# Attention with a gated FFN on eight cores: start-up order of x, weights and constants, 1/std on Pool, rows of x further ahead at the output

## The chip, the cores and the metric

The program runs on the 8 cores of one Trainium2 chip. Each core computes 1024 of the 8192 rows of the sequence, and no core talks to another. The metric is the device time of the slowest core, in microseconds (us), as a median of several runs; smaller is better. A core has TensorE (PE, matrix products), VectorE (DVE), ScalarE (ACT), Pool (GpSimd) and SyncE (SP, which here only issues DMAs). All DMAs of a core, whichever engine issues them, run on the same 16 DMA engines.

## The reference

For a sequence x of 8192 rows and 2048 features, after a layer norm without weights:

```python
xn = _layernorm(x, axis=-1)                  # (x - mean) / sqrt(var + 1e-5)
q, k, v = (proj(Wq), proj(Wk), proj(Wv))     # 16 heads of 128
scores = 30 * tanh((q @ k.T / sqrt(128)) / 30)
allowed = (j <= i) & (i - j < 1024)          # causal, window of 1024
attn = softmax(where(allowed, scores, min)) @ v
s = attn @ Wo.T
bw = where(w >= 0, 1, -1) * mean(abs(w), axis=1, keepdims=True)
g = silu(xn @ bw.T + bias)
y = x + s * g
```

## The kernel before

A core needs its own 1024 rows and the 1024 before them (the halo), a slab of 16 tiles of 128 rows: tiles 0 to 7 of the slab are the halo, 8 to 15 its own rows.

**Preparation.** For each tile, SP loads x into one of six buffers (`xbuf`, line 151; tile t waits until tile t - 6 has been normalized). DVE makes mean and variance (`bn_stats` and `bn_aggr`, lines 513 to 518). ACT makes 1/std by a logarithm and an exponential (`rstd`, lines 439 and 441), in its program between evictions. Pool makes minus mean times 1/std (line 202) and the normalized bfloat16 tile `xn_tm` (line 207, four buffers). PE transposes it by 16 products with the identity into PSUM (line 290), and ACT evicts it in two halves to the feature-major `xn_fm` (line 446).

**Projections of a pair of heads.** The 16 heads are done as 8 pairs. A pair has 20 projection tiles, numbered T: 8 V tiles (line 308, 32 products each), 8 K tiles (line 298) and 4 Q tiles (line 317), 16 products each, into two PSUM banks in turn. In pair 0, V and K tiles are mixed with the transposes: four tiles of x are transposed, then T = 0 to 15 go by blocks of 512 rows (V, V, K, K), the transposes of one x tile behind each of T = 0 to 11, and the four Q tiles come last. From pair 1 on, the scores and the values of the pair before run between the projection tiles.

**Weights.** Pool issues the loads, 1 MB each in the SBUF (f32 in HBM, cast on the way, line 198), into a ring of five. Their places in Pool's program, between normalizations, set when they start: Wv of pair 0 behind tile 0, Wk behind tile 2, Wq behind tile 8.

**End.** After pair 7 come the 32 FFN tiles (line 414), whose gates are kept, and 32 output tiles n (line 427). For each, DVE multiplies with the gate (line 646, which frees the PSUM bank) and adds the rows of x (`xr`, line 651) into one of four `out_st` buffers; SP loads `xr` (line 185, ring of four) and stores y (line 191). In SP's program the load for n = 3 stands behind the store of n = 0, and so on. The last Wo loads are issued by Pool behind tiles n = -1, 7 and 15.

Of the kernel before, what the change touches and what calls it, by code (L numbers as in the profile page):

```python
# [24 lines left out]
NW = 5  # L25
VP = 130

SEMS = (
    "const_ld", "x_st", "x_mv", "x_rstd", "x_nmr", "xn_done", "xtr_mm", "xev",
    "ones_set", "proj_mm", "ev_act", "ev_dve", "s_mm", "tanh_done", "exp_done", "mask_done",  # L30
    "pv_mm", "rc_done", "norm_done", "o_tr", "abs_row", "abs_sum", "diag_set", "sgn_done", "bias_half", "u_done",
    "th_done", "z_done", "out_done", "x_log",
)
SEM_RINGS = {"x_ld": NXB, "w_ld": NW, "bias_ld": 4, "nat_ld": 1, "xr_ld": 4, "y_st": 4}


def build_nc():
# [31 lines left out]
    nat = nc.alloc_sbuf_tensor("nat", [128, 1024], F32)  # L69
    asum = nc.alloc_sbuf_tensor("asum", [128, 2, 16], F32)  # L70
# [15 lines left out]
    xr = nc.alloc_sbuf_tensor_at("xr", [128, 4, 512], F32, offset=at(k_fm[1]))  # L86
# [22 lines left out]
    def T_out(n):  # L109
        return 196 + n  # L110

# [34 lines left out]

    def prog_sync(e):
        for t in range(16):
            if t >= NXB:
                e.wait_ge(S["xn_done"], t - NXB + 1)  # L150
            e.dma_start(out=xbuf[t % NXB][:], in_=xs[t * 128:(t + 1) * 128, :]).then_inc(R["x_ld"][t % NXB], 16)
# [28 lines left out]
        for n in range(32 + 2):  # L180
            if n < 32:
                ob, tc = n // 8, n % 8
                if n >= 4:
                    e.wait_ge(S["out_done"], n - 3)
                e.dma_start(out=xr[:, n % 4], in_=xs[1024 + tc * 128:1024 + tc * 128 + 128,
                                                    ob * 512:ob * 512 + 512]).then_inc(R["xr_ld"][n % 4], 16)
            if n >= 2:
                m = n - 2
                ob, tc = m // 8, m % 8
                e.wait_ge(S["out_done"], m + 1)  # L190
                e.dma_start(out=y[tc * 128:tc * 128 + 128, ob * 512:ob * 512 + 512],
                            in_=out_st[:, m % 4]).then_inc(R["y_st"][m % 4], 16)
# [3 lines left out]
    def prog_gpsimd(e):  # L196
        def load(n, src):
            e.dma_start(out=w_tile(n), in_=src.rearrange("p a b -> p (a b)")).then_inc(R["w_ld"][n % NW], 16)

        for t in range(16):  # L200
            e.wait_ge(S["x_rstd"], t + 1)
# [3 lines left out]
            if t >= NXT:  # L205
                e.wait_ge(S["xtr_mm"], t - NXT + 1)
            e.tensor_scalar(xn_tm[:, t % NXT], xbuf[t % NXB][:], mv[:, t, 3:4], mv[:, t, 4:5],  # L207
                            ALU.mult, ALU.add).then_inc(S["xn_done"], 1)
            if t == 0:
                load(w_v(0), wv[0])  # L210
            if t == 2:
                load(w_k(0), wk[0])
            if t == 8:
                load(w_q(0), wq[0])
            if t == 13:
                load(w_k(1), wk[1])
            if t == 15:
                load(w_v(1), wv[1])
        e.wait_ge(S["proj_mm"], 16)
        load(w_q(1), wq[1])  # L220
        load(w_k(2), wk[2])
        e.wait_ge(S["proj_mm"], 20)
# [53 lines left out]
    def prog_tensor(e):  # L276
        e.wait_ge(S["const_ld"], 16 * 4)
# [7 lines left out]
        def x_transpose(t):  # L285
# [3 lines left out]
            for dk in range(16):  # L289
                m = e.transpose(tp(t)[:, dk * 128:dk * 128 + 128],  # L290
                                xn_tm[:, t % NXT, dk * 128:dk * 128 + 128], ident[:])
            m.then_inc(S["xtr_mm"], 1)
# [73 lines left out]
        for t in range(4):  # L366
            x_transpose(t)
        for T in range(20):
            nb, i = T // 4, T % 4
# [4 lines left out]
            if T == 16:  # L374
                e.wait_ge(R["w_ld"][w_q(0) % NW], w_val(w_q(0)))
            if T < 16 and i < 2:
                e.wait_ge(S["xev"], 8 * nb + 4 * i + 4)
                v_tile(0, T, 2 * nb + i)
            elif T < 16:
                k_tile(0, T, i - 2, nb)  # L380
            else:
                q_tile(0, T, (T - 16) % 2, (T - 16) // 2)
            if T < 12:
                x_transpose(4 + T)
        for g in range(1, NG):
            for t in range(20):
# [13 lines left out]
                attention(g - 1, t)  # L400
        for ob in range(4):
# [29 lines left out]
    def prog_scalar(e):  # L431
        e.dma_start(out=ident[:], in_=identh).then_inc(S["const_ld"], 16)
        e.dma_start(out=tri[:], in_=trih).then_inc(S["const_ld"], 16)
# [277 lines left out]
```

## Time and profile before

| | |
|---|---|
| median of 3 runs | 985.83 us (983.09 to 988.07) |
| the profiled execution | 984.67 us |
| its span on the slowest core (core 1) | 983.1 us |
| spans of the eight cores | 972.3 to 983.1 us |
| PE, matmul busy | 931.2 us (95%) |
| DVE, ACT, Pool busy | 36%, 37%, 11% |
| last output tiles of PE, core 1 | 859.5 to 978.5 us |

The profile is one execution; the time of a run includes 1.6 us around the span here. PE is busy nearly throughout, so its pauses are few: most of them lie before 46 us and after 880 us. Times in the trace count from the span's start, on each core by itself.

### The profile page before, as it was taken

To read this page: it belongs to the slowest core of one execution; us is meant where nothing else is said; L and a number is where in the kernel's file an instruction comes from. 1 tells how busy PE (TensorE), PEld (TensorE's weight loads), DVE (VectorE), ACT (ScalarE), POOL (GpSimd) and SP (SyncE) were. 2 spreads that over 40 slices of the span, in tenths; PEclk is the share of its full clock that TensorE was granted. 3 is DMA by queue.
4 is the path that set the end of the run, shared out by engine and by line. 5 is a ranking of instruction groups with operands and counts; after the bars stand their busy time and mean duration, and the time that the engine had idled before them with its cause. 6 is when DMAs were issued, how large, how long until landed. Compare 5 with 4: busy or idle time off the path is not lost.

```text
span 983.1 us, 16333 instructions; the slowest of 8 cores (972.3 to 983.1 us)
## 1 busy us (share of the span) xinstructions
PE 931.2 (95%) x6432; PEld 573.9 (58%) x6432; DVE 351.0 (36%) x749; ACT 361.7 (37%) x406; POOL 108.4 (11%) x112
## 2 busy tenths in 40 slices
PE   0499999999999999999999999999999999998998
PEld 0376546855865785586578558657845554443443
DVE  1772013333233333323233232323336565332443
ACT  0456244424443442444444344444436641100000
POOL 0545100000000000000000000000003335410000
PEclk9999999999999999999999999999999999999899
DMA  8797454161434317033431614342140433489763
GB/s 262 165 296 173 77 102 86 28 116 46 97 71 92 70 34 134 28 92 70 92 71 41 127 29 91 70 92 49 36 100 7 92 53 77 86 176 198 173 199 121
DMA packets 40523, 98.74 MB, mean 100 GB/s; under 512 B 20224, under 2 KB 20480, under 8 KB 33280
## 3 DMA queue, kind: packets, MB, share of 16 engines
q0 software_dynamic: 5760, 41.95, 24.3%
q1 hardware_dynamic: 34112, 55.59, 19.8%
q8 instruction: 52, 0.85, 0.3%
q10 hardware_dynamic: 576, 0.17, 0.1%
q14 instruction: 23, 0.19, 0.1%
HBM read 127.05 MB, written 8.39 MB: 138 GB/s over the span
## 4 chain that ended last, share of the span: by engine, by line
PE 90%; DMA 7%; DVE 1%; issue 1%; ACT 1%; POOL 0%; ACTq 0%; SPq 0%; DVEq 0%; POOLq 0%
PE pr_ps L308 23%; PE pr_ps L298 22%; PE pr_ps L317 11%; PE pr_ps L414 11%; PE pr_ps L427 8%; PE o_ps L352 7%; PE s_ps L337 5%; DMA xr<-xs 3%; DMA vcol_sb<-vcol 2%; DMA wring<-wv 2%; PE s_ps L290 1%; PE s_ps L340 1%; DVE om L646 0%; PE pr_ps L406 0%; DVE stats L513 0%
## 5 line engine op out<-in xcount | busy, mean ns | idle before, releaser
L455 ACT ACTIVATE s_ps<-s_ps 128x1024 f32<-128x1024 f32 x144 | 145.3, 1009 | 344.5 <-PE s_ps L337 205.4
L308 PE MATMUL pr_ps<-wring,xn_fm 128*128 128x256 bf16 x2048 | 236.5, 274 | 4.9 <-DMA wring<-wv 4.9
L298 PE MATMUL pr_ps<-xn_fm,wring 128*128 128x512 bf16 x1024 | 231.3, 379 | 0.0
L308 PEld LDWEIGHTS pr_ps<-wring,xn_fm 128*128 128x128 bf16 x2048 | 200.8, 98 | 35.8 <-issue 5.2
L298 PEld LDWEIGHTS pr_ps<-xn_fm,wring 128*128 128x128 bf16 x1024 | 99.1, 98 | 111.4
L461 ACT ACTIVATE ebuf<-s_ps 128x1024 bf16<-128x1024 f32 x144 | 147.5, 1024 | 21.2 <-ACT s_ps L455 0.9
L427 PE MATMUL pr_ps<-wring,o_fm 128*128 128x512 bf16 x512 | 112.7, 383 | 6.3 <-DVE om L646 6.3
L317 PE MATMUL pr_ps<-xn_fm,wring 128*128 128x512 bf16 x512 | 114.1, 379 | 0.0
L414 PE MATMUL pr_ps<-wring,xn_fm 128*128 128x512 bf16 x512 | 113.6, 379 | 0.1
L582 DVE CAST k_fm<-pr_ps 128x512 bf16<-128x512 f32 x56 | 38.7, 691 | 175.5 <-PE pr_ps L298 175.5
L585 DVE CAST v_aug<-pr_ps 128x512 bf16<-128x512 f32 x56 | 38.7, 691 | 145.3 <-PE pr_ps L308 145.3
L427 PEld LDWEIGHTS pr_ps<-wring,o_fm 128*128 128x128 bf16 x512 | 50.4, 99 | 68.4 <-issue 9.4
L317 PEld LDWEIGHTS pr_ps<-xn_fm,wring 128*128 128x128 bf16 x512 | 49.9, 98 | 58.7
L414 PEld LDWEIGHTS pr_ps<-wring,xn_fm 128*128 128x128 bf16 x512 | 49.8, 98 | 58.0 <-issue 0.3
L337 PE MATMUL s_ps<-q_fm,k_fm 128*128 128x512 bf16 (+3 forms) x288 | 80.7, 343 | 0.0
L352 PEld LDWEIGHTS o_ps<-v_aug,ebuf 128*128 128x128 bf16 x1152 | 67.9, 97 | 7.6 <-issue 1.3
L352 PE MATMUL o_ps<-v_aug,ebuf 128*128 128x129 bf16 x1152 | 70.6, 219 | 0.7 <-DVE ebuf L555 0.7
L290 PE MATMUL s_ps<-ident,xn_tm 128*128 128x128 bf16 x256 | 20.1, 242 | 33.2 <-POOL xn_tm L207 29.7
L513 DVE BATCH_NORM_STATS2 stats<-xbuf 128x6 f32<-128x512 f32 x64 | 39.5, 680 | 18.9 <-DMA xbuf<-xs 18.8
L589 DVE CAST q_fm<-pr_ps 128x512 bf16<-128x512 f32 x28 | 19.4, 691 | 67.1 <-PE pr_ps L317 67.1
L251 POOL TENSOR_TENSOR ubuf<-ubuf,bias_sb 128x512 f32<-128x512 f32 x24 | 36.0, 1498 | 56.8 <-DVE ubuf L632 54.9
L632 DVE TENSOR_TENSOR ubuf<-pr_ps,alpha_b 128x512 f32<-128x512 f32 x32 | 22.1, 690 | 51.9 <-PE pr_ps L414 51.7
(45 smaller groups left out, 439.7 us busy)
## 6 DMA issues: line engine op xcount, KB each, us to landing
xbuf<-xs SPq DMA_DIRECT2D x16, 1024.0 KB, 13.9
nat<-wfr SPq DMA_DIRECT2D x32, 512.0 KB, 5.8
wring<-wv POOLq DMA_DIRECT2D x8, 1024.0 KB, 9.3
wring<-wk POOLq DMA_DIRECT2D x8, 1024.0 KB, 9.1
wring<-wq POOLq DMA_DIRECT2D x8, 1024.0 KB, 9.9
wring<-wf POOLq DMA_DIRECT2D x8, 1024.0 KB, 8.9
wring<-wo POOLq DMA_DIRECT2D x8, 1024.0 KB, 14.2
xr<-xs SPq DMA_DIRECT2D x32, 256.0 KB, 5.5
```

Source lines behind the costliest of these rows:

```text
L298: m = e.matmul(pr_ps[:, T % 2], w[:, dk, oc * 128:oc * 128 + 128], xn_fm[:, dk, nb * 512:nb * 512 + 512], start=(dk == 0), stop=(dk == 15))
L308: m = e.matmul(pr_ps[:, T % 2, c * 256:c * 256 + 256], xn_fm[:, dk, rows:rows + 128], w[:, dk], start=(dk == 0), stop=(dk == 15))
L317: m = e.matmul(pr_ps[:, T % 2], w[:, dk, oc * 128:oc * 128 + 128], xn_fm[:, dk, 1024 + nb * 512:1024 + nb * 512 + 512], start=(dk == 0), s ...
L337: m = e.matmul(bank[:, 0:cut], k_fm[p][:, h, (kc + s) * 128:(kc + s + 1) * 128], q_fm[p][:, h, q0:q0 + cut], start=True, stop=True)
L352: m = e.matmul(o_ps[:, j, 0:129], ebuf[:, 9 * qB + slot_of(c), j * 128:j * 128 + 128], v_aug[p][:, 4 * qB + c, h, 0:129], start=(c == j), ...
L414: m = e.matmul(pr_ps[:, T % 2], xn_fm[:, dk, 1024 + tc * 128:1024 + tc * 128 + 128], w_half(w_f(ob, dk // 8))[:, dk % 8], start=(dk == 0), ...
L427: m = e.matmul(pr_ps[:, T % 2], o_fm[:, dk, tc * 128:tc * 128 + 128], w_half(w_o(ob, dk // 8))[:, dk % 8], start=(dk == 0), stop=(dk == 15))
L455: e.activation(s_ps[:, b:b + 2], s_ps[:, b:b + 2], AF.Tanh, scale=float(SCALE / CAP)).then_inc(S["tanh_done"], 1)
L461: e.activation(ebuf[:, 2 * k:2 * k + 2], s_ps[:, b:b + 2], AF.Exp, scale=float(CAP)).then_inc(S["exp_done"], 1)
L513: m = e.bn_stats(stats[:, t % 2, 6 * c:6 * c + 6], xbuf[t % NXB][:, 512 * c:512 * c + 512])
L582: m = e.tensor_copy(k_fm[p][:, oc, nb * 512:nb * 512 + 512], pr_ps[:, T % 2])
L585: m = e.tensor_copy(v_aug[p][:, 2 * j:2 * j + 2, :, 0:128], pr_ps[:, T % 2].rearrange("p (c h d) -> p c h d", c=2, h=2))
```

## The change

- **Order of x.** Tile t of the slab is now loaded from rows `x_row(t)`: own rows first (t = 0 to 7), the halo behind. Blocks of V and K in pair 0 follow it; the four Q tiles, which need own rows only, come as T = 8 to 11. Two x tiles are transposed ahead of T = 0, two behind it, then one behind each tile up to T = 12. The transposes of a tile release the eviction in halves.
- **1/std.** Pool computes it itself by a power with exponent -0.5 (a tile `mhalf`), in front of its other small operation. ACT has no `rstd` any more.
- **Weights.** Wv of pair 0 is issued by Pool before everything else; Wk, Wq and the two loads of pair 1 each one normalization earlier (for Wk, behind tile 1). Wq of pair 1 and Wk of pair 2 now wait for tile 20 instead of 16.
- **Constants.** Only the identity is loaded at the start, and PE waits for it alone. The other three are loaded from ACT's queue behind the eviction of x tile 8, and DVE's copies of `vcol_sb` come after all statistics.
- **Output.** `xr` has 12 buffers (eight lie in `ebuf`); 12 loads are issued at once and the next ones behind the stores, 12 tiles ahead.

PE's program at the start, before (`L290` are transposes, 16 to an x tile; `L308` V tiles, `L298` K tiles):

```order
L290 MATMUL s_ps<-ident,xn_tm 128x128 x64
L308 MATMUL pr_ps<-wring,xn_fm 128x256 x32
L290 MATMUL s_ps<-ident,xn_tm 128x128 x16
L308 MATMUL pr_ps<-wring,xn_fm 128x256 x32
L290 MATMUL s_ps<-ident,xn_tm 128x128 x16
L298 MATMUL pr_ps<-xn_fm,wring 128x512 x16
```

And after the change (`L315` transposes, `L333` V, `L323` K):

```order
L315 MATMUL s_ps<-ident,xn_tm 128x128 x32
L333 MATMUL pr_ps<-wring,xn_fm 128x256 x32
L315 MATMUL s_ps<-ident,xn_tm 128x128 x32
L333 MATMUL pr_ps<-wring,xn_fm 128x256 x32
L315 MATMUL s_ps<-ident,xn_tm 128x128 x16
L323 MATMUL pr_ps<-xn_fm,wring 128x512 x16
```

The transposes of two x tiles moved from before the first V tile to behind it.

Pool's program at the start, before (`wring` is the ring of weights):

```order
L202 TENSOR_SCALAR mv<-mv 128x1
L207 TENSOR_SCALAR xn_tm<-xbuf_43,mv 128x2048
L198 DMA wring<-wv 128x4096
L202 TENSOR_SCALAR mv<-mv 128x1
L207 TENSOR_SCALAR xn_tm<-xbuf_44,mv 128x2048
```

And after:

```order
L222 MEMSET mhalf 128x1
L220 DMA wring<-wv 128x4096
L227 TENSOR_TENSOR mv<-mv,mhalf 128x1
L229 TENSOR_SCALAR mv<-mv 128x1
L234 TENSOR_SCALAR xn_tm<-xbuf_43,mv 128x2048
L227 TENSOR_TENSOR mv<-mv,mhalf 128x1
L229 TENSOR_SCALAR mv<-mv 128x1
L234 TENSOR_SCALAR xn_tm<-xbuf_44,mv 128x2048
L220 DMA wring<-wk 128x4096
```

The load of Wv stands before the first tile, Wk behind the second, and each tile has one small operation more.

SP's program at the output, before:

```order
L185 DMA xr<-xs 128x512 x3
L191 DMA y<-out_st 128x512
L185 DMA xr<-xs 128x512
L191 DMA y<-out_st 128x512
L185 DMA xr<-xs 128x512
```

And after, from the eleventh of the twelve first loads:

```order
L203 DMA xr_64<-xs 128x512
L203 DMA xr_65<-xs 128x512
L211 DMA y<-out_st 128x512
L203 DMA xr_54<-xs 128x512
L211 DMA y<-out_st 128x512
```

Each load behind a store is now the one for twelve tiles on (`xr_54` is the first buffer again), where it was for three.

```diff
@@ -23,15 +23,16 @@
 NXB = 6
 NXT = 4
 NW = 5
+NXR = 12
 VP = 130
 
...
+    mhalf = nc.alloc_sbuf_tensor("mhalf", [128, 1], F32)
...
@@ -83,7 +85,10 @@
     diag = nc.alloc_sbuf_tensor_at("diag", [128, 4, 128], F32, offset=at(k_fm[0]) + 6144)
...
-    xr = nc.alloc_sbuf_tensor_at("xr", [128, 4, 512], F32, offset=at(k_fm[1]))
+
+    xr = [nc.alloc_sbuf_tensor_at(f"xr{i}", [128, 512], F32,
+                                  offset=at(k_fm[1]) + 2048 * i if i < 4 else at(ebuf) + 2048 * (i - 4))
+          for i in range(NXR)]
...
@@ -110,6 +115,18 @@
         return 196 + n
 
 
+    def block0(T):
+        if 8 <= T < 12:
+            return None, T - 8
+        return ((T if T < 8 else T - 4) // 4), T % 4
+
+
+    def follow0(T):
+        if T == 0:
+            return (2, 3)
+        return (T + 3,) if T <= 12 else ()
+
+
...
@@ -143,12 +160,16 @@
...
+    def x_row(t):
+        return (t * 128 + 1024) % SLAB
 
     def prog_sync(e):
         for t in range(16):
             if t >= NXB:
                 e.wait_ge(S["xn_done"], t - NXB + 1)
-            e.dma_start(out=xbuf[t % NXB][:], in_=xs[t * 128:(t + 1) * 128, :]).then_inc(R["x_ld"][t % NXB], 16)
+            e.dma_start(out=xbuf[t % NXB][:], in_=xs[x_row(t):x_row(t) + 128, :]).then_inc(R["x_ld"][t % NXB], 16)
...
@@ -177,19 +198,20 @@
...
-        for n in range(32 + 2):
-            if n < 32:
-                ob, tc = n // 8, n % 8
-                if n >= 4:
-                    e.wait_ge(S["out_done"], n - 3)
-                e.dma_start(out=xr[:, n % 4], in_=xs[1024 + tc * 128:1024 + tc * 128 + 128,
-                                                    ob * 512:ob * 512 + 512]).then_inc(R["xr_ld"][n % 4], 16)
-            if n >= 2:
-                m = n - 2
-                ob, tc = m // 8, m % 8
-                e.wait_ge(S["out_done"], m + 1)
-                e.dma_start(out=y[tc * 128:tc * 128 + 128, ob * 512:ob * 512 + 512],
-                            in_=out_st[:, m % 4]).then_inc(R["y_st"][m % 4], 16)
+        def xr_load(n):
+            ob, tc = n // 8, n % 8
+            e.dma_start(out=xr[n % NXR][:], in_=xs[1024 + tc * 128:1024 + tc * 128 + 128,
+                                                   ob * 512:ob * 512 + 512]).then_inc(R["xr_ld"][n % NXR], 16)
+
+        for n in range(NXR):
+            xr_load(n)
+        for n in range(32):
+            ob, tc = n // 8, n % 8
+            e.wait_ge(S["out_done"], n + 1)
+            e.dma_start(out=y[tc * 128:tc * 128 + 128, ob * 512:ob * 512 + 512],
+                        in_=out_st[:, n % 4]).then_inc(R["y_st"][n % 4], 16)
+            if n + NXR < 32:
+                xr_load(n + NXR)
...
@@ -197,29 +219,31 @@
         def load(n, src):
             e.dma_start(out=w_tile(n), in_=src.rearrange("p a b -> p (a b)")).then_inc(R["w_ld"][n % NW], 16)
 
+        e.memset(mhalf[:], -0.5).then_inc(S["half_set"], 1)
+        load(w_v(0), wv[0])
+        e.wait_ge(S["half_set"], 1)
         for t in range(16):
+            e.wait_ge(S["x_mv"], t + 1)
+            e.tensor_tensor(mv[:, t, 3:4], mv[:, t, 5:6], mhalf[:], ALU.pow).then_inc(S["x_rstd"], 1)
             e.wait_ge(S["x_rstd"], t + 1)
             e.tensor_scalar(mv[:, t, 4:5], mv[:, t, 0:1], mv[:, t, 3:4], -1.0, ALU.mult, ALU.mult).then_inc(
                 S["x_nmr"], 1)
             e.wait_ge(S["x_nmr"], t + 1)
             if t >= NXT:
-                e.wait_ge(S["xtr_mm"], t - NXT + 1)
+                e.wait_ge(S["xtr_mm"], 2 * (t - NXT + 1))
             e.tensor_scalar(xn_tm[:, t % NXT], xbuf[t % NXB][:], mv[:, t, 3:4], mv[:, t, 4:5],
                             ALU.mult, ALU.add).then_inc(S["xn_done"], 1)
-            if t == 0:
-                load(w_v(0), wv[0])
-            if t == 2:
+            if t == 1:
                 load(w_k(0), wk[0])
-            if t == 8:
+            if t == 7:
                 load(w_q(0), wq[0])
-            if t == 13:
+            if t == 12:
                 load(w_k(1), wk[1])
-            if t == 15:
+            if t == 14:
                 load(w_v(1), wv[1])
-        e.wait_ge(S["proj_mm"], 16)
+        e.wait_ge(S["proj_mm"], 20)
         load(w_q(1), wq[1])
         load(w_k(2), wk[2])
-        e.wait_ge(S["proj_mm"], 20)
         load(w_v(2), wv[2])
...
@@ -274,7 +298,7 @@
         load(w_o(3, 1), wo[3, :, 8:16])
 
     def prog_tensor(e):
-        e.wait_ge(S["const_ld"], 16 * 4)
+        e.wait_ge(S["ident_ld"], 16)
 
...
@@ -286,10 +310,11 @@
             e.wait_ge(S["xn_done"], t + 1)
             if t >= 2:
                 e.wait_ge(S["xev"], 2 * (t - 1))
-            for dk in range(16):
-                m = e.transpose(tp(t)[:, dk * 128:dk * 128 + 128],
-                                xn_tm[:, t % NXT, dk * 128:dk * 128 + 128], ident[:])
-            m.then_inc(S["xtr_mm"], 1)
+            for half in range(2):
+                for dk in range(8 * half, 8 * half + 8):
+                    m = e.transpose(tp(t)[:, dk * 128:dk * 128 + 128],
+                                    xn_tm[:, t % NXT, dk * 128:dk * 128 + 128], ident[:])
+                m.then_inc(S["xtr_mm"], 1)
 
...
@@ -363,25 +388,28 @@
                 if i == L[u] + 2:
                     values(g, u)
 
-        for t in range(4):
+
+
+        for t in range(2):
             x_transpose(t)
         for T in range(20):
-            nb, i = T // 4, T % 4
             if T == 0:
                 e.wait_ge(R["w_ld"][w_v(0) % NW], w_val(w_v(0)))
             if T == 2:
                 e.wait_ge(R["w_ld"][w_k(0) % NW], w_val(w_k(0)))
-            if T == 16:
+            if T == 8:
                 e.wait_ge(R["w_ld"][w_q(0) % NW], w_val(w_q(0)))
-            if T < 16 and i < 2:
-                e.wait_ge(S["xev"], 8 * nb + 4 * i + 4)
-                v_tile(0, T, 2 * nb + i)
-            elif T < 16:
-                k_tile(0, T, i - 2, nb)
+            a, i = block0(T)
+            if a is None:
+                q_tile(0, T, i % 2, i // 2)
+            elif i < 2:
+
+                e.wait_ge(S["xev"], 8 * a + 4 * i + 4)
+                v_tile(0, T, 2 * ((a + 2) % 4) + i)
             else:
-                q_tile(0, T, (T - 16) % 2, (T - 16) // 2)
-            if T < 12:
-                x_transpose(4 + T)
+                k_tile(0, T, i - 2, (a + 2) % 4)
+            for t in follow0(T):
+                x_transpose(t)
...
...
@@ -429,21 +458,12 @@
             m.then_inc(S["proj_mm"], 1)
 
     def prog_scalar(e):
-        e.dma_start(out=ident[:], in_=identh).then_inc(S["const_ld"], 16)
-        e.dma_start(out=tri[:], in_=trih).then_inc(S["const_ld"], 16)
-        e.dma_start(out=meanm[:], in_=meanh).then_inc(S["const_ld"], 16)
-        e.dma_start(out=vcol_sb[:], in_=vcol).then_inc(S["const_ld"], 16)
-
-        def rstd(t):
-            e.wait_ge(S["x_mv"], t + 1)
-            e.activation(mv[:, t, 2:3], mv[:, t, 5:6], AF.Ln).then_inc(S["x_log"], 1)
-            e.wait_ge(S["x_log"], t + 1)
-            e.activation(mv[:, t, 3:4], mv[:, t, 2:3], AF.Exp, scale=-0.5).then_inc(S["x_rstd"], 1)
+        e.dma_start(out=ident[:], in_=identh).then_inc(S["ident_ld"], 16)
 
         def x_evict(t):
-            e.wait_ge(S["xtr_mm"], t + 1)
             for half in range(2):
-                e.copy(xn_fm[:, 8 * half:8 * half + 8, t * 128:t * 128 + 128],
+                e.wait_ge(S["xtr_mm"], 2 * t + half + 1)
+                e.copy(xn_fm[:, 8 * half:8 * half + 8, x_row(t):x_row(t) + 128],
                        tp(t)[:, 1024 * half:1024 * half + 1024].rearrange("p (a b) -> p a b", b=128)).then_inc(
                     S["xev"], 1)
 
...
-        rstd(0)
-        for t in range(4):
-            rstd(t + 1)
+        for t in range(2):
             x_evict(t)
         for T in range(20):
             e.wait_ge(S["proj_mm"], T + 1)
-            nb, i = T // 4, T % 4
-            if T < 16 and i < 2:
-                j = 2 * nb + i
+            a, i = block0(T)
+            if a is None:
+                oc, qb = i % 2, i // 2
+                e.copy(q_fm[0][:, oc, qb * 512:qb * 512 + 512], pr_ps[:, T % 2]).then_inc(S["ev_act"], 1)
+            elif i < 2:
+                j = 2 * ((a + 2) % 4) + i
                 e.copy(v_aug[0][:, 2 * j:2 * j + 2, :, 0:128],
                        pr_ps[:, T % 2].rearrange("p (c h d) -> p c h d", c=2, h=2)).then_inc(S["ev_act"], 1)
-            elif T < 16:
+            else:
+                nb = (a + 2) % 4
                 e.copy(k_fm[0][:, i - 2, nb * 512:nb * 512 + 512], pr_ps[:, T % 2]).then_inc(S["ev_act"], 1)
-            else:
-                oc, qb = (T - 16) % 2, (T - 16) // 2
-                e.copy(q_fm[0][:, oc, qb * 512:qb * 512 + 512], pr_ps[:, T % 2]).then_inc(S["ev_act"], 1)
-            if T < 12:
-                if T + 5 < 16:
-                    rstd(T + 5)
-                x_evict(4 + T)
+            for t in follow0(T):
+                x_evict(t)
+                if t == 8:
+
+                    e.dma_start(out=tri[:], in_=trih).then_inc(S["const_ld"], 16)
+                    e.dma_start(out=meanm[:], in_=meanh).then_inc(S["const_ld"], 16)
+                    e.dma_start(out=vcol_sb[:], in_=vcol).then_inc(S["const_ld"], 16)
...
@@ -503,10 +525,6 @@
         gate(31)
 
     def prog_vector(e):
-        e.wait_ge(S["const_ld"], 16 * 4)
-        for h in range(2):
-            m = e.tensor_copy(v_aug[0][:, :, h, 128:129], vcol_sb[:])
-        m.then_inc(S["ones_set"], 1)
         for t in range(16):
             e.wait_ge(R["x_ld"][t % NXB], 16 * (t // NXB + 1))
             for c in range(4):
@@ -516,6 +534,9 @@
             e.bn_aggr(mv[:, t, 0:2], stats[:, t % 2]).then_inc(S["x_st"], 1)
             e.wait_ge(S["x_st"], 2 * t + 2)
             e.tensor_scalar(mv[:, t, 5:6], mv[:, t, 1:2], EPS, None, ALU.add).then_inc(S["x_mv"], 1)
+        e.wait_ge(S["const_ld"], 16 * 3)
+        for h in range(2):
+            e.tensor_copy(v_aug[0][:, :, h, 128:129], vcol_sb[:])
 
         e.wait_ge(S["xn_done"], 16)
         for h in range(2):
...
```

## Rows read from the trace of the kernel before

**Rows 1.** Cores: time from first to last instruction, mean granted TensorE clock
```profile
core 1: 983.1 us, clock 0.996
...
core 3: 981.7 us, clock 0.997
```

**Rows 2.** Chain of waits, core 1, start: start us, us, what
```profile
2.47 17.92 DMA vcol_sb<-vcol
...
28.23 17.12 DMA wring<-wv
...
52.75 3.49 PE pr_ps L308 x32
...
57.13 3.45 PE pr_ps L298 x16
60.59 0.89 PE s_ps L290 x16
...
128.66 3.45 PE pr_ps L298 x16
```

**Rows 3.** Timeline, core 1, start: start us, us, engine, line, what, [idle before <-releaser]
```profile
20.64 2.46 DVE L513 BATCH_NORM_STATS2 stats<-xbuf 128x6 f32<-128x512 f32 x4
...
23.69 2.47 DVE L513 BATCH_NORM_STATS2 stats<-xbuf 128x6 f32<-128x512 f32 x4
...
25.81 0.26 POOL L202 TENSOR_SCALAR mv<-mv 128x1 f32<-128x1 f32 x1 [25.11 <-ACT mv L441]
26.24 2.05 POOL L207 TENSOR_SCALAR xn_tm<-xbuf,mv 128x2048 bf16<-128x2048 f32 x1 [0.18 <-POOL mv L202]
...
28.43 1.86 PE L290 MATMUL s_ps<-ident,xn_tm 128*128 128x128 bf16 x16 [28.43 <-POOL xn_tm L207]
...
30.39 1.93 ACT L446 COPY xn_fm<-s_ps 128x1024 bf16<-128x1024 bf16 x2 [3.01 <-PE s_ps L290]
...
45.60 6.26 PE L308 MATMUL pr_ps<-wring,xn_fm 128*128 128x256 bf16 x32 [4.93 <-DMA wring<-wv]
...
51.95 0.59 ACT L473 CAST v_aug<-pr_ps 128x512 bf16<-128x512 f32 x1 [9.26 <-PE pr_ps L308]
```

**Rows 4.** Timeline, core 1, end: same columns
```profile
909.59 0.69 DVE L651 TENSOR_TENSOR out_st<-om,xr 128x512 f32<-128x512 f32 x1 [9.93 <-DMA xr<-xs]
...
911.03 19.14 PE L427 MATMUL pr_ps<-wring,o_fm 128*128 128x512 bf16 x80 [5.40 <-DVE om L646]
```

**Rows 5.** Chain of waits, core 1, end
```profile
911.03 67.50 PE pr_ps L427 x304
```

**Rows 6.** DMA issues near 1.1, 35.3 and 68.7 us: KB, us to landing
```profile
xbuf<-xs SPq DMA_DIRECT2D x1, 1024.0 KB, 7.8
...
wring<-wk POOLq DMA_DIRECT2D x1, 1024.0 KB, 19.2
...
wring<-wq POOLq DMA_DIRECT2D x1, 1024.0 KB, 15.6
```

**Rows 7.** DMA queues, 30:33, then 36:39: packets, MB, share of 16 engines
```profile
q1 hardware_dynamic: 95, 0.78, 71.8%
...
q0 software_dynamic: 35, 0.29, 61.7%
q1 hardware_dynamic: 32, 0.26, 33.4%
```

**Rows 8.** The page, costliest groups: the two-operand add on Pool
```profile
L251 POOL TENSOR_TENSOR ubuf<-ubuf,bias_sb 128x512 f32<-128x512 f32 x24 | 36.0, 1498 | 56.8 <-DVE ubuf L632 54.9
```

**Rows 9.** DMA issues of stores at 890.2 and 893.6 us
```profile
y<-out_st SPq DMA_DIRECT2D x1, 256.0 KB, 13.8
...
y<-out_st SPq DMA_DIRECT2D x1, 256.0 KB, 16.2
```

**Rows 10.** TensorE's waits before line 427, core 3: us in total, times
```profile
  DVE om L646: 3.4, 2
```

**Rows 11.** Chain of waits, core 3, end
```profile
910.17 67.42 PE pr_ps L427 x304
```

More of the change, by code:

```diff
@@ L25 @@
 NW = 5
+NXR = 12
 VP = 130
 SEMS = (
-    "const_ld", "x_st", "x_mv", "x_rstd", "x_nmr", "xn_done", "xtr_mm", "xev",
+    "ident_ld", "const_ld", "half_set", "x_st", "x_mv", "x_rstd", "x_nmr", "xn_done", "xtr_mm", "xev",
     "ones_set", "proj_mm", "ev_act", "ev_dve", "s_mm", "tanh_done", "exp_done", "mask_done",
     "pv_mm", "rc_done", "norm_done", "o_tr", "abs_row", "abs_sum", "diag_set", "sgn_done", "bias_half", "u_done",
-    "th_done", "z_done", "out_done", "x_log",
+    "th_done", "z_done", "out_done",
 )
-SEM_RINGS = {"x_ld": NXB, "w_ld": NW, "bias_ld": 4, "nat_ld": 1, "xr_ld": 4, "y_st": 4}
+SEM_RINGS = {"x_ld": NXB, "w_ld": NW, "bias_ld": 4, "nat_ld": 1, "xr_ld": NXR, "y_st": 4}
 def build_nc():
@@ L518, in prog_vector @@
             e.tensor_scalar(mv[:, t, 5:6], mv[:, t, 1:2], EPS, None, ALU.add).then_inc(S["x_mv"], 1)
+        e.wait_ge(S["const_ld"], 16 * 3)
+        for h in range(2):
+            e.tensor_copy(v_aug[0][:, :, h, 128:129], vcol_sb[:])
         e.wait_ge(S["xn_done"], 16)
@@ L646, in prog_vector @@
             e.tensor_tensor(om[:, n % 2], pr_ps[:, T % 2], zview(tc, ob), ALU.mult).then_inc(S["ev_dve"], 1)
-            e.wait_ge(R["xr_ld"][n % 4], 16 * (n // 4 + 1))
+            e.wait_ge(R["xr_ld"][n % NXR], 16 * (n // NXR + 1))
             if n >= 4:
@@ L650, in prog_vector @@
             e.wait_ge(S["ev_dve"], T - 19)
-            e.tensor_tensor(out_st[:, n % 4], om[:, n % 2], xr[:, n % 4], ALU.add).then_inc(S["out_done"], 1)
+            e.tensor_tensor(out_st[:, n % 4], om[:, n % 2], xr[n % NXR][:], ALU.add).then_inc(S["out_done"], 1)
     with contextlib.ExitStack() as stack:
```

## The prediction, made before the changed kernel ran

> **What bounds the kernel now.** I read the page first: TensorE (PE) is busy 95% of the span, so only its pauses, and what is slow around them, can be won. Then the list of cores [rows 1]: the slowest core sets the time, core 1 at 983.1 us, with core 3 close behind at 981.7. Then the chain of waits over the first 130 us [rows 2]: it starts with the load of `vcol_sb`, 17.92 us, behind which VectorE (DVE) sits though it needs no such constant for its statistics, and goes on to the load of Wv, issued at 28.23 and 17.12 us long; the second V tile starts at 52.75 and the first K tile at 57.13. From there PE never pauses: 18 projection tiles (3.45 to 3.49 us each) and 10 groups of transposes (0.89) fill 57.13 to 128.66, where pair 1 begins. The timeline [rows 3] has the steps in between. Last, the end of the program [rows 4, 5]: an add into `out_st` sat 9.93 us waiting for its rows of x, PE 5.40 us behind it, and its last 19 tiles took 67.50 us, 1.9 more than 19 times 3.455. Everything between runs without a pause worth the name on the page, and the change doesn't touch it.
>
> **The head, part by part.** Counted on core 1.
>
> *Constants and Wv.* DVE no longer waits for `vcol_sb`; it starts when x tile 0 is there. Alone, that tile took 7.8 us from its issue at 1.06 [rows 6], so 8.9. But Wv now goes out at about 1.2, into the same 16 DMA engines. What sharing costs is shown by 36 to 39 us [rows 7]: 35 packets of weights and 32 of x, one for one, in 48 engine-microseconds, thus 1.4 us for a pair. A tile of either kind is 8 packets per engine, so a weight tile takes 11.2 us beside x. Its first packets come late: between 30 and 33 us, 2 to 5 us after Wv's issue, only x packets ran [rows 7]. So I let Wv begin at 6, when x tile 0 is half through: its other four packets take 5.6 us, it lands at 11.5; Wv lands near 18; x tile 1 at 19.5. The other bound is sharing from the first packet: x tile 0 at 13, Wv at 14.5, tile 1 at 17. The rows show the late start, so I take the first case.
> The Trainium skill (DMA: Bandwidth & Descriptors, Queues, rings and completion order) says that each DMA engine goes round the queues that have work, a packet at a time. That speaks against sending Wv ahead at once, since it slows exactly the x tiles that start the chain; this trace agrees (35 packets to 32).
>
> *Statistics and normalization.* DVE needs 3.05 us a tile (20.64 to 23.69) and is done 3.1 after it starts [rows 3]. The two activations and their semaphores (with a table load before the first) leave the path; the power on Pool takes their place. No row shows a power. The nearest is Pool's 128x1 operation at 0.26; the far end is 1.50, what its 128x512 two-operand add takes [rows 8]. I take 0.26, with two gaps of 0.17. Below nothing it can't go. Pool then needs about 3.1 us from ready statistics to normalized tile, 2.05 of it the normalization. Tile 1: landed 19.5, statistics 22.8, normalized 25.9. At the far end 1.2 us more here, and a Pool period of 4.4 us instead of 3.1, equal to what PE takes for a tile and its transposes (4.35), so still no bound by itself.
>
> *PE's start.* Transposes come in halves now (1.86 us for 16, cold): first half of tile 1 done at 27.0, two evictions (1.93 together) until 29.1. First V tile at 29.2, with Wv long there; before, it was 45.60. It runs cold as before, 6.26 us [rows 3] instead of 3.5, to 35.4. Only two tiles were transposed ahead of it (four before), so tiles 2 and 3 come now, and ScalarE must first evict the V tile (0.59), then both (3.9): second V tile at 40.4, a new pause of 3 us. After it transposes of tile 4, and the first K tile at 44.9. Before, it was 57.0. Wk is issued at about 26.1 (after the second tile) and took 19.2 us when it shared the engines [rows 6], which gives 45.3: late by 0.4 at most. In the other case of sharing it is 41.6, if Wk is there.
>
> *From there on* one group of transposes more stands in the row (11, not 10): 0.9. Order of Q and K tiles costs nothing, each is 3.45. So pair 1 starts 12.1 − 0.9 = 11.2 us earlier, if x keeps up. Does it? Before, x tile 6 could be asked for only when the first normalization ended, at 28.3 [rows 3]; that gap goes. Sixteen x tiles at 3.2 to 3.5 us, three weight tiles at 11.2 less the 3.4 that x advances meanwhile, from 2.8 on: the last x tile lands near 80. PE wants its transposes 11 x 4.35 us after 44.9, near 92, and landing must be some 6.5 ahead: 85. Five microseconds of margin at the end, about one at tiles 5 and 11. Wq is the tight one: issued after tile 7, near 54.5, and 15.6 long when last seen [rows 6], so at 70.1; the first Q tile wants it at 71. I charge 0.5 for all of this: 10.7 gained, and cores 1, 3, 5 and 6 alike, which all waited for Wv. The moved constants cost ScalarE 2 us of issuing once, inside the slack that it has in each step (2.5 us of work in 4.35); the copies of ones move behind the statistics, where DVE is idle.
>
> **The tail.** Rows of x were asked for two tiles ahead of use, and behind a store; now twelve. Every xr wait goes. What is late next is the store: `out_st` has four buffers, and a store issued while Wo loads took 13.8 and 16.2 us [rows 9]; the add four tiles on wants it after 13.0. That leaves 0.8 and 3.2 us on DVE. PE forgives 4.5: it lost 5.40 while DVE lost 9.93 [rows 4], since a second PSUM bank is free. So nothing. The queue holds as many transfers as before in that stretch, one load for each store; the twelve at once come near 808, where nothing is waited for. Core 1 gains 5.4 + 1.9 = 7.3. But core 3 lost only 3.4 in waits [rows 10] and 67.42 − 65.64 = 1.8 in pace [rows 11]: 981.7 − 5.2 = 976.5, against 975.8 for core 1. The tail is worth 983.1 − 976.5 = 6.6 to the slowest core.
>
> **Sum.** 983.1 − 6.6 − 10.7 = 965.8 span. The profiled execution took 984.67, 1.6 more than its span: 967.4. That execution was 1.2 below the median of 985.83, which would make 968.6; the other case of sharing pulls down, and I take 968.
>
> **Rivals.**
> 1. *The x stream or a weight tile sets the head's pace.* For it: Wk and Wq due within a microsecond of their use, tiles 5 and 11 too, the power unknown. Against: five microseconds at the end, and Q tiles that need no new x. If Wq comes at its Wk-like 19.2 us (73.7) and two x tiles are late by 2, the head gives 4 to 5: 974.
> 2. *The stores take over in the tail.* For it: 16.2 us against 13.0. Against: PE's 4.5. If stores lose 3 us more in each of the two Wo stretches, PE pauses 1 to 3 us twice and then runs slow for a while, and 5 of the 6.6 are not gained: 973.
> 3. *No change:* a head gain eaten by both, under 5 us left: 982.
> 4. *Slower:* PE stays at its cold pace. The first V tile took 6.26 us instead of 3.49, after a pause of 4.93 [rows 2, 3]. If x comes so late that PE pauses before each tile, each costs 2.8 more plus its pause. To end over 0.5% slower the whole must lose 17 + 5 = 22 us, that is eight such tiles. Against it: the second V tile was at full pace, 3.49 us, right after one group of transposes [rows 2]. Were all 18 slow, 50 − 17 = 33 us slower; at twelve, 17: 1002.
>
> **Chances.** Forecast 0.62 (own range 961 to 972; the low end is the other case of sharing, 3.3 earlier, and a little more at the tail), rival 1 0.15, rival 2 0.13, rival 3 0.05, rival 4 0.05. Range 960 to 976: it takes in rivals 1 and 2 and leaves about 0.15 out. A difference under 0.5%, 5 us, can't be told from none here. Faster: 0.62 + 0.15 + 0.13 = 0.90 and a little of rival 3, 0.91; same 0.05; slower 0.04.
>
> **What would show it.** First x tile landing 10 to 12 us after issue (not 8) and Wv 16 to 17; first V tile on core 1 between 26 and 30, second about 11 later with a pause of 3 before it; first K tile 42 to 46; pair 1 at 115 to 119; no wait of PE for Wq over 1. In the tail no wait for xr at all, waits for stores under 4 on DVE and none on PE, and 32 tiles in 111 us. I am wrong if PE waits for x tiles after 50, if a Pool power takes over 1 us, or if PE still pauses near the second pair of Wo loads.

## The result, and the profile after

The changed kernel takes 972.22 us (971.33 to 974.33, 4 runs), the kernel before 984.46 (4 runs beside it). The ratio is 0.9873, 95% interval 0.985 to 0.9896: 12.5 us less. Forecast were 968 us and 17 us less. The direction was right and the time lies in the range (960 to 976), but just above the forecast's own range (961 to 972): where it fell short is told below. Some executions of a kernel found the cores of one die, or of both, at a lower granted clock and took longer; they are in the medians given here but not in the ratios, so kernels are compared by ratio. The profiled execution of the changed kernel, 974.33 us, is the longest of its four.

Spans of the changed kernel, as in [rows 1] (columns: span of the core, mean granted TensorE clock):

```profile
core 1: 971.9 us, clock 0.994
...
core 3: 971.9 us, clock 0.995
core 4: 963.6 us, clock 0.998
core 5: 972.8 us, clock 0.996
```

Core 5 is the slowest of this execution. Its chain of waits at the start answers to [rows 2]:

```profile
1.51 17.39 DMA xbuf<-xs
...
28.76 6.50 PE pr_ps L333 x32
...
39.75 3.65 PE pr_ps L333 x32
...
44.30 3.45 PE pr_ps L323 x16
...
57.96 1.04 ACT xn_fm L466
...
59.25 3.65 PE pr_ps L333 x32
```

No constant and no Wv stands in it any more; it begins with the second x tile. The timeline of the same core, as in [rows 3], shows the new operation on Pool and three pauses of TensorE (PE), each until an eviction to `xn_fm`:

```profile
13.09 0.57 POOL L227 TENSOR_TENSOR mv<-mv,mhalf 128x1 f32<-128x1 f32 x1 [10.83 <-DVE mv L536]
...
28.76 6.50 PE L333 MATMUL pr_ps<-wring,xn_fm 128*128 128x256 bf16 x32 [1.31 <-ACT xn_fm L466]
...
39.75 3.65 PE L333 MATMUL pr_ps<-wring,xn_fm 128*128 128x256 bf16 x32 [2.70 <-ACT xn_fm L466]
...
59.25 3.65 PE L333 MATMUL pr_ps<-wring,xn_fm 128*128 128x256 bf16 x32 [1.87 <-ACT xn_fm L466]
```

The first scores come one projection tile after pair 1 starts, and tell what the head gave on core 5. Before, then after:

```profile
132.99 0.22 PE L337 MATMUL s_ps<-q_fm,k_fm 128*128 128x128 bf16 x1
```

```profile
121.85 0.22 PE L362 MATMUL s_ps<-q_fm,k_fm 128*128 128x128 bf16 x1
```

11.1 us earlier on core 5. The four cores that had waited 4.8 us or more for Wv (1, 3, 5 and 6) came 9.5 to 11.1 earlier, the other four 4.7 to 7.4. The end of the program, as in [rows 4]:

```profile
902.08 0.69 DVE L672 TENSOR_TENSOR out_st<-om,xr 128x512 f32<-128x512 f32 x1 [9.78 <-DMA y<-out_st]
...
903.52 8.84 PE L456 MATMUL pr_ps<-wring,o_fm 128*128 128x512 bf16 x29 [5.25 <-DVE om L667]
```

The add sits 9.78 us where it sat 9.93 on core 1, one output tile later (n = 11, not 10), and PE pauses 5.25 us where it paused 5.40. What it waits for has changed: a store, no longer rows of x. The pause costs more than itself: from 849 to 898 us the granted clock of core 5 was 1.00, from 903 to 925 it was 0.88, so for part of that stretch PE ran at the lower of its two levels (1.2 and 2.4 GHz).

Means over all eight cores, of one execution each, tell more than the slowest core does. The tail is the time from the first output tile to the end (us):

| kernel | first scores, mean | tail, mean | tail, longest |
|---|---|---|---|
| before | 129.4 | 120.4 | 123.6 (core 1) |
| head alone (`head_only`) | 121.4 | 121.0 | 123.8 (core 1) |
| output part alone (`out_only`) | 128.8 | 116.5 | 119.9 (core 3) |
| changed | 121.5 | 118.5 | 123.2 (core 5) |
| changed, eight store buffers (`out8`) | 121.1 | 115.0 | 115.3 (core 0) |

### The profile page after: what moved, and what is told of

Its sections match the earlier page's. It is cut to its first block, busy times and chain, and to the rows that moved or that the text cites. A ratio compares the mean times of both kernels' runs of the same rounds, so it can differ in the third digit from the quotient of the medians.

```text
span 972.8 us, 16290 instructions; the slowest of 8 cores (962.8 to 972.8 us)
## 1 busy us (share of the span) xinstructions
PE 930.4 (96%) x6432; PEld 572.7 (59%) x6432; DVE 352.0 (36%) x749; ACT 355.0 (36%) x373; POOL 117.7 (12%) x129
## 4 chain that ended last, share of the span: by engine, by line
PE 91%; DMA 6%; DVE 1%; ACT 1%; issue 1%; POOL 0%; DVEq 0%; SPq 0%; ACTq 0%; POOLq 0%
PE pr_ps L333 23%; PE pr_ps L323 23%; PE pr_ps L342 11%; PE pr_ps L443 11%; PE pr_ps L456 7%; PE o_ps L377 7%; PE s_ps L362 5%; DMA y<-out_st 4%; DMA xbuf<-xs 2%; PE s_ps L315 1%; PE s_ps L365 1%; ACT xn_fm L466 1%; DVE om L667 0%; PE pr_ps L435 0%; DVE out_st L672 0%
## 5 line engine op out<-in xcount | busy, mean ns | idle before, releaser
L333 PE MATMUL pr_ps<-wring,xn_fm 128*128 128x256 bf16 x2048 | 236.7, 275 | 5.9 <-ACT xn_fm L466 5.9
L323 PE MATMUL pr_ps<-xn_fm,wring 128*128 128x512 bf16 x1024 | 231.0, 379 | 0.0
L333 PEld LDWEIGHTS pr_ps<-wring,xn_fm 128*128 128x128 bf16 x2048 | 200.9, 99 | 37.5 <-issue 6.4
L323 PEld LDWEIGHTS pr_ps<-xn_fm,wring 128*128 128x128 bf16 x1024 | 99.2, 98 | 111.6
L667 DVE TENSOR_TENSOR om<-pr_ps,xn_fm 128x512 f32<-128x512 f32 x32 | 22.1, 691 | 53.9 <-PE pr_ps L456 53.9
L315 PE MATMUL s_ps<-ident,xn_tm 128*128 128x128 bf16 x256 | 18.4, 230 | 23.7 <-POOL xn_tm L234 23.7
## 6 DMA issues: line engine op xcount, KB each, us to landing
xbuf<-xs SPq DMA_DIRECT2D x16, 1024.0 KB, 18.3
wring<-wk POOLq DMA_DIRECT2D x8, 1024.0 KB, 10.7
xr<-xs SPq DMA_DIRECT2D x32, 256.0 KB, 10.4
```

The costliest lines, as they stand in the source:

```text
L323: m = e.matmul(pr_ps[:, T % 2], w[:, dk, oc * 128:oc * 128 + 128], xn_fm[:, dk, nb * 512:nb * 512 + 512], start=(dk == 0), stop=(dk == 15))
L333: m = e.matmul(pr_ps[:, T % 2, c * 256:c * 256 + 256], xn_fm[:, dk, rows:rows + 128], w[:, dk], start=(dk == 0), stop=(dk == 15))
```

## The experiments

Each ran beside the kernel before on the same chip; ratios are to that, with their 95% interval. The changed kernel's is 0.9873 (0.985 to 0.9896). Where a ratio and a single core's trace are compared, mind that the kernel's time is that of its slowest core.

**Which part gave the gain?** First the head alone, the output part set back to the loop of the kernel before:

```diff
-NXR = 12
+NXR = 4
...
-        for n in range(NXR):
-            xr_load(n)
...
+        for n in range(32 + 2):
```

> The changed kernel with its output part set back to that of the kernel before (4 buffers for the rows of x, loaded in the old order). Theory A (the head gave all of the gain, the longer read-ahead at the output gave nearly nothing, since the waits for stores took the place of the waits for x): 971 to 974 us, like the changed kernel within 2 us; VectorE waits for x rows about 8 to 10 us once near the second pair of Wo loads, and TensorE pauses 3 to 6 us behind it. Theory B (the tail gave about the 6.6 us forecast and the head only about 5): 978 to 980 us.

Measured: 977.67 us, 0.9943 (0.9922 to 0.9963), 5.6 us less than before. That is near theory B's time. But the trace shows the head at its full worth: first scores at 120.0 to 122.6 us on the eight cores, 125.3 to 133.0 before. The waits for x rows stay as theory A has them, here of VectorE (DVE) on core 5:

```profile
DVE out_st L669 <- DMA xr<-xs: 15.8, 4, 8.5
```

(columns of such rows: us in all, times, longest). So neither theory holds as it was put. The head is worth 9.9 to 12.0 us at the first scores on the four cores that were late, and 3.5 to 6.5 on the others. Its mean gain is 8.0, and the mean tail gives back only 0.6 of it. The time of the slowest core falls less for another reason: before, the slow cores were the four with the late head; now all heads are even, and the core with the longest of eight tails decides.

Then the output part alone, on the kernel before (12 buffers and the new loop of stores and loads):

> The kernel before with the output part of the change alone (12 buffers for the rows of x, 12 loads ahead). Theory A: 981 to 985 us, within 2.5 us of the kernel before; no wait for x rows any more, but VectorE waits 4 to 10 us for a store near the second pair of Wo loads. Theory B: 977 to 979 us.

Measured: 980.17 us, 0.9969 (0.9955 to 0.9984), 3.1 us less, between the two theories. Waits for x rows are gone and core 1 waits for stores instead:

```profile
DVE out_st L655 <- DMA y<-out_st: 12.7, 6, 7.4
```

Here the mean tail is 3.9 us shorter, but the cores with late heads still set the time (979.2 and 979.1 us on cores 1 and 3, 969.1 to 970.9 on cores 0, 2, 4 and 7). The two parts make 8.7 us apart and 12.5 together: alone, each leaves the other's slow cores. The same output part is worth 3.1 us by itself and, by the ratios, 6.9 on top of the head (0.9943 against 0.9873).

**Why do stores wait?** Stores from ScalarE's queue:

```diff
         for n in range(32):
-            ob, tc = n // 8, n % 8
-            e.wait_ge(S["out_done"], n + 1)
-            e.dma_start(out=y[tc * 128:tc * 128 + 128, ob * 512:ob * 512 + 512],
-                        in_=out_st[:, n % 4]).then_inc(R["y_st"][n % 4], 16)
             if n + NXR < 32:
+                e.wait_ge(S["out_done"], n + 1)
                 xr_load(n + NXR)
...
         gate(31)
+        for n in range(32):
+            ob, tc = n // 8, n % 8
+            e.wait_ge(S["out_done"], n + 1)
+            e.dma_start(out=y[tc * 128:tc * 128 + 128, ob * 512:ob * 512 + 512],
+                        in_=out_st[:, n % 4]).then_inc(R["y_st"][n % 4], 16)
```

> The changed kernel with the stores of y issued from ScalarE's queue instead of SyncE's, so that they stand in a ring of their own and no load of x rows lies ahead of them. Theory A1 (a store is late because in one ring it waits behind the loads of x rows, one for one, while the Wo packets alternate with that ring): stores near the second pair of Wo loads land in under 12 us instead of 17 to 23, TensorE pauses under 1 us in the tail, 966 to 969 us. Theory A2 (the Wo loads alone fill the DMA engines, whatever the ring): stores still take over 15 us, 971 to 974 us.

Measured: 974.98 us, 0.991 (0.9888 to 0.9933): not better than the changed kernel. Core 3 still waits 18.3 us in all:

```profile
DVE out_st L674 <- DMA y<-out_st: 18.3, 5, 7.3
```

A ring of its own does not help the time. A1 falls as it was put, that the order within the ring is the cause.

Without the x rows behind the first twelve loads (the adds use other rows, so the output is not the right one):

> The changed kernel without the 20 loads of x rows behind the first twelve; the adds from tile 12 on use the rows that lie in the buffers, so part of the output is computed from other rows of x. Theory A1: the stores land as fast as with a ring of their own, no pause of TensorE in the tail, 965 to 968 us. Theory A2: stores still wait for the Wo packets, 970 us or more.

Measured: 968.35 us, 0.9845 (0.9822 to 0.9868), and all cores within 963.5 to 965.3. And, in a later run, without the last five Wo loads (the products use what lies in the ring):

> The changed kernel without the last five loads of Wo; output tiles from 8 on multiply with whatever lies in the ring, so most of the output is not the product with Wo. If the burst is made by Wo loads and x rows together (either one taken away is enough, as taking the x rows was): stores land in under 6 us, no pause of TensorE in the tail, 963 to 967 us. If the x rows alone hold the stores up: stores still over 12 us and pauses remain.

Measured: 968.02 us, 0.984 (0.9816 to 0.9864), and not one wait for a store on any core. So either traffic taken away is enough. (Three kernels end near 968.2 us, these two and `out8` below; their intervals overlap the changed kernel's at its lower edge, and it is the traces that set them apart.) The DMA issues of core 5 between 870 and 900 us (columns: KB each, median us to landing; queues: packets, MB, share of the 16 engines) show why. The changed kernel:

```profile
q1 hardware_dynamic: 2063, 3.77, 53.4%
q0 software_dynamic: 300, 2.12, 43.7%
...
y<-out_st SPq DMA_DIRECT2D x6, 256.0 KB, 17.7
```

Without the later x rows:

```profile
q0 software_dynamic: 288, 2.10, 41.8%
q1 hardware_dynamic: 1165, 2.12, 19.1%
...
y<-out_st SPq DMA_DIRECT2D x9, 256.0 KB, 3.7
```

And with the stores in ScalarE's ring (q10), so that q1 holds the x rows alone:

```profile
q0 software_dynamic: 319, 2.25, 48.7%
q1 hardware_dynamic: 1183, 2.16, 29.1%
```

Eight output tiles last 27.6 us. In that time two Wo loads need 41.8% of 30 us, 12.5; eight stores 19.1%, 5.7; eight loads of x rows 29.1%, 8.7. Together 26.9 of 27.6 us. This sum is an estimate from three runs, and rather low: without the Wo loads, stores and x rows in one ring took 56.3% for 4.50 MB, which is 15.7 us for eight of each instead of 14.4. So over eight tiles the engines have about what is asked of them, give or take a microsecond.

Within the eight tiles it is uneven. While both Wo loads run, from 885 to 897 us on core 5, the changed kernel has

```profile
q0 software_dynamic: 212, 1.61, 83.9%
q1 hardware_dynamic: 223, 0.41, 16.1%
```

The packets go one for one, but those of Wo are large and cast, and take 83.9% of the engines; 0.41 MB of stores and x rows pass where seven transfers of 256 KB, 1.8 MB, are wanted. The rest piles up and is worked off behind the Wo loads (0.58 to 0.74 MB in each 2 us from 900 to 906). With the stores in ScalarE's ring, the same stretch shows

```profile
q0 software_dynamic: 193, 1.44, 79.7%
q1 hardware_dynamic: 197, 0.37, 11.9%
q10 hardware_dynamic: 197, 0.37, 8.0%
```

The stores have their own turn here, and yet 0.37 MB pass where they would need 0.91. A load 12 tiles ahead asks as much of the engines as one three ahead: the read-ahead moved the wait from the load to the store beside it, which has the least time to spare.

The last five Wo loads one at a time:

```diff
                 load(w_o(1, 1), wo[1, :, 8:16])
-                load(w_o(2, 0), wo[2, :, 0:8])
+        e.wait_ge(S["proj_mm"], T_out(3) + 1)
+        load(w_o(2, 0), wo[2, :, 0:8])
         e.wait_ge(S["proj_mm"], T_out(7) + 1)
         load(w_o(2, 1), wo[2, :, 8:16])
+        e.wait_ge(S["proj_mm"], T_out(11) + 1)
         load(w_o(3, 0), wo[3, :, 0:8])
```

> The changed kernel with the last five loads of Wo issued one at a time, behind the FFN and behind output tiles 3, 7, 11 and 15, instead of two, two and one behind the FFN and tiles 7 and 15. Theory A3 (two Wo loads at once, beside loads of x rows and stores, ask more of the DMA engines than they give in the 13 us that a store has; it is the burst that hurts): VectorE waits for stores under 4 us at any tile, TensorE has no pause over 1 us in the tail on any core, cores end within 4 us of each other, 965 to 969 us. Theory A4 (the engines are short over the whole tail, not only in a burst): the waits come elsewhere, 971 to 974 us.

Measured: 970.18 us, 0.985 (0.9831 to 0.9868). Six of eight cores have no pause in the tail; core 4, the slowest at 969.4, still waits:

```profile
DVE out_st L674 <- DMA y<-out_st: 14.6, 7, 6.7
```

The mean tail is 115.6 us instead of 118.5, but the interval overlaps the changed kernel's, and theory A3 asked for more: no pause over 1 us and cores within 4 us (here 962.9 to 969.4). The burst is part of the cause; with engines this full, one Wo load at a time still runs over on some cores.

Eight buffers for finished tiles instead of four:

```diff
+    out_st = [nc.alloc_sbuf_tensor_at(f"out_st{i}", [128, 512], F32,
+                                      offset=(at(v_aug[1]) if i < 4 else at(k_fm[0])) + 2048 * (i % 4))
+              for i in range(8)]
...
```

> The changed kernel with eight buffers for finished output tiles instead of four (the other four lie in memory that the FFN has left), so a store has 26.8 us to land instead of 13.0. Theory A5 (the DMA engines have just enough for the tail on average, and four buffers are too few to ride over the stretches beside Wo loads, where stores took up to 22.6 us): no wait for a store over 1 us on any core, no pause of TensorE in the tail, cores within 4 us of each other, 965 to 968 us. Theory A6 (the engines are short on average): waits only move to later tiles, 969 us or more.

Measured: 968.18 us, 0.9842 (0.9826 to 0.9858), spans of 962.6 to 965.9, no wait for a store on any core. Yet the stores are still slow on core 5 between 870 and 900 us, at engines as full:

```profile
q1 hardware_dynamic: 2508, 4.57, 53.6%
q0 software_dynamic: 289, 2.10, 46.4%
...
y<-out_st SPq DMA_DIRECT2D x9, 256.0 KB, 11.7
```

A5 holds: 26.8 us for a store instead of 13.0 ride over it. What the tail could still give is 3 to 4 us below the changed kernel (3.1 by the ratios, 4.0 by the medians).

**The head.** Wv behind the first normalization again:

```diff
-        load(w_v(0), wv[0])
...
+            if t == 0:
+                load(w_v(0), wv[0])
```

> The changed kernel with the load of Wv issued behind the first normalization, as in the kernel before (Wk behind the second as in the changed one). Theory D (Wv at once is needed for the early start): x tile 1 lands 4 to 6 us earlier than now, but Wv only near 32 us, so the first V tile starts at 32 to 34 us instead of 27 to 29 and the kernel takes 974 to 978 us. Rival (Wv ahead costs the x tiles as much as it gains, since they share the DMA engines packet for packet): first V tile within 1.5 us of the changed kernel's, 971 to 974 us.

Measured: 978.72 us, 0.993 (0.9906 to 0.9955). On core 5 the second x tile is there at 12.5 us instead of 18.9, and it doesn't matter, since the first V tile waits for Wv:

```profile
30.77 5.65 PE L334 MATMUL pr_ps<-wring,xn_fm 128*128 128x256 bf16 x32 [9.63 <-DMA wring<-wv]
```

It starts at 30.77, 2.0 us later than in the changed kernel and earlier than the 32 to 34 of theory D; first scores come at 122.3 to 125.0 on the cores, 2.4 later in the mean. By the ratios the kernel is 5.6 us slower; the other 3 us have no cause in the head. In the profiled execution core 5, at 979.4, paused 6.6 us in its tail. So D's direction holds, and part of its time is the chance of the tail.

1/std on ScalarE again, the edit being `rstd` of the kernel before with `rstd(T + 4)` ahead of each wait for tile T:

> The changed kernel with 1/std made by ScalarE's logarithm and exponential again, four tiles ahead. My theory: Pool's power (0.55 us) stands against two activations of 0.2 and three semaphores, so the first V tile starts within 1 us of now, 27 to 30 us, and the time is within 1.5 us of the changed kernel's (971 to 974). Rival (ScalarE's order of work matters: the activations wait for statistics while an eviction stands behind them): TensorE waits for x tiles 1 us or more between 40 and 100 us, 974 to 978 us.

Measured: ratio 0.9875 (0.9854 to 0.9896), the changed kernel's; the profiled execution took 971.32 us. The first V tile starts at 27.54 on core 6, first scores come at 120.2 to 121.8. The power gives nothing in this kernel: with the two activations of 0.20 us in its place the start is as early.

x tile 7 transposed ahead of projection tile 4:

```diff
-        if T == 0:
-            return (2, 3)
-        return (T + 3,) if T <= 12 else ()
+        return {0: (2, 3), 1: (4,), 2: (5,), 3: (6, 7)}.get(T, (T + 4,) if T <= 11 else ())
```

> The changed kernel with x tile 7 transposed ahead of projection tile 4 instead of right ahead of tile 5, and each later x tile one projection tile earlier. Theory C (the pause of 1.87 us ahead of tile 5 comes only because that V tile reads x tile 7, whose eviction starts when TensorE has just transposed it): the pause goes and pair 1 starts 1.5 to 1.9 us earlier on every core; 1 to 2 us less in the time where the tail does not give it back: 970 to 972 us. Rival (x tiles then come late at later steps): TensorE waits for a normalized tile 1 us or more somewhere between 50 and 95 us, no gain.

Measured: 970.61 us, 0.9866 (0.9846 to 0.9886). Theory C holds on the trace: on core 5, PE waits for evictions only twice, and the first scores come at 119.96 instead of 121.85, the pause earlier. The time shows next to nothing of it, as PE pauses 6.8 us in core 5's tail. The row of waits, in the changed kernel and here:

```profile
PE pr_ps L333 <- ACT xn_fm L466: 5.9, 3, 2.7
```

```profile
PE pr_ps L331 <- ACT xn_fm L464: 4.0, 2, 2.7
```

**Together.** The Wo loads apart and x tile 7 earlier:

> Both edits together: the Wo loads one at a time and x tile 7 transposed earlier. If theories A3 and C hold: 963 to 967 us, with pair 1 starting near 116 to 118 us and no pause of TensorE over 1 us in the tail. If only one holds: 967 to 971 us.

Measured: 969.87 us, 0.9845 (0.9824 to 0.9866). Six cores end at 961.9 to 964.1, but core 1 pauses 5.1 us and ends at 969.7: the spread loads are not enough. With the eight buffers added:

> The changed kernel with eight output buffers, the Wo loads one at a time and x tile 7 transposed earlier. Under A5: no wait for stores, pair 1 near 116 to 117 us, rest 846 us behind it: 963 to 966 us. Under A6: 968 us or more.

Measured: 965.22 us, 0.9812 (0.9796 to 0.9828). It beats the kernel before by 18.5 us, its interval lies clear below the changed kernel's, no core waits for a store, and the cores are even (the shortest and the longest span):

```profile
core 0: 961.1 us, clock 0.997
...
core 3: 963.0 us, clock 0.998
```

## Why the prediction was partly right

**Head: right in size and in most steps, one pause missed.** 10.4 us at the first scores of core 1, where 10.7 were forecast, and 9.5, 11.1 and 9.9 on cores 3, 5 and 6, which were to gain alike. The first V tile (29.2 forecast, 27.4 on core 1 and 28.76 on core 5), the second with its pause (40.4; 37.8 and 39.75, a pause of 2.70 for 3), the first K tile (44.9; 43.88 and 44.13) came in as worked out, a little early. The power cost 0.57 us, between the bounds of 0.26 and 1.50 and nearer the low one. Wq and Wk were not waited for.

Two steps were off. The first x tile was to share with Wv and land 10 to 12 us after its issue; it took 7.2 us on core 1 and 8.7 on core 5, where 7.8 were seen on core 1 before [rows 6]. Wv's first packets came on core 1 between 5.5 and 6 us, as assumed, but on core 5 behind 6.5, with only 5 of them before 8 us, when that x tile was nearly through:

```profile
q1 hardware_dynamic: 56, 0.34, 63.5%
...
q0 software_dynamic: 5, 0.04, 12.3%
```

(queues of core 5 from 6 to 8 us). It was the second x tile that paid, 17.4 us on core 5, landed at 18.9 (19.5 forecast). After that the packets went one for one, as assumed: 24 of weights and 25 of x from 12 to 14 us. The other miss: the sum counted the groups of transposes in the row ("11, not 10") and no pause among them, without looking at who reads what is transposed. Projection tile 5 is a V tile that needs x tile 7, transposed right ahead of it. That is a wait the change adds, 1.87 us, and the sum lacked it. The first K tile, a microsecond early, and the 0.5 charged for late loads that did not come hid most of it: that the total came out right is in part luck.

**Tail: the step that failed.** It was "a store issued while Wo loads took 13.8 and 16.2 us ... leaves 0.8 and 3.2 us on DVE ... So nothing". Stores took up to 22.6 us there, DVE on core 5 lost 9.78 at one add, and PE paused 5.25: the sign that the prediction had named for being wrong, a pause near the second pair of Wo loads. The landing times of before were read off a run in which the adds had been held up by x rows; with the adds on time, stores probably come sooner into the same full engines; no run isolates this. I had counted transfers per queue ("as many transfers as before"), not the engines' time, of which some 27 of 27.6 us were spoken for, nor that Wo takes 83.9% of it while it runs. Rival 2, at 0.13, is what happened, nearly at its price of 973. Over all cores the read-ahead shortened the mean tail from 120.4 to 118.5 us, where 115.0 are left when no store is waited for.

**Sum.** 10.7 + 6.6 were forecast. From slowest core to slowest core of the two profiled executions, the first scores came 10.1 us earlier (131.95 on core 1, 121.85 on core 5), the first output tile 9.9 (859.5 and 849.6), and the tail was only 0.4 shorter (123.6 and 123.2): 10.3 in all. Of the 8.2 us by which core 5's tail is longer than 115.0, 5.25 are the pause, and most of the rest is the slower pace behind it. That execution was the changed kernel's longest; by the ratio the gain is 12.5, so the others gave some 2 us more, in the tail or in the stretch named next. The 6.6 itself was about right in size for a tail without waits: with stores freed (`out8`) the gain is 15.5 us, where 17 were forecast, and the missed pause of 1.87 is in that too.

One term stood in no part of the sum. Between first scores and first output tile a core takes 727.5 or 729.3 us, in either kernel; core 1 took 727.5 before and 729.4 after, at a granted clock of 0.98 from 670 to 770 us behind a pause of 2 us ahead of line 435 (PE waits for `diag`), and core 5 with the same pause had 1.00. So 1.8 us come and go by core and execution in the part that the change doesn't touch.

Not settled: why one core's stores are slow and another's, with the same traffic, not (in `best`, core 1 paused 5.1 us in the execution in which core 5 had no wait at all). It changes from execution to execution too: core 4 of the changed kernel ended at 963.6 us in one and at 969.8 in another. No run here bears on it.

## What to carry to other kernels

When a transfer that held an engine up is moved ahead, ask for the busy time of the DMA engines in that stretch, load by load, before counting the gain. Here they were full, and the wait went to the transfer with the least time to spare; less traffic or more buffers for finished tiles took it away, a ring of its own did not, and spreading the large loads did so in part. Where the slowest of eight cores decides, a pause that hits one or two of them eats a gain that all have, and two changes that mend different cores give more together (12.5 us) than apart (8.7). And work that looks dense is so only if each tile's inputs were made a step earlier.

## What was not expected of the hardware

- A store of 256 KB took 3.7 us (median) beside Wo loads without x rows and 17.7 with them, though its packets cost the least: 5.7 us of engine time for eight stores against 8.7 for as many bytes of x rows read.
- A ring of its own gave the stores their turn but not their time. The Trainium skill (DMA: Bandwidth & Descriptors, Queues, rings and completion order) says that each DMA engine takes the queues in turn, a packet at a time, from which I had expected the stores to gain; the trace agrees on the turns (193, 197 and 197 packets from 885 to 897 us on core 5). Yet stores issued from 870 to 900 us took 15.3 us where the shared ring gave 13.6 on core 3, and 15.7 where it gave 17.7 on core 5 (medians), and the kernel was not faster (0.991 against 0.9873).
- Wv, issued by Pool at 1.58 us, had its first packets between 5.5 and 6 us on cores 1, 2, 4 and 7 and behind 6.5 on the other four, while x tiles issued by SyncE were already under way.
